# Final normalisation of each 1024-row group placed among the second layer's dense sums

**Trace summary.** One profiled execution on the slowest core, in us unless ns is written; L12 is line 12 of the kernel. 1 busy time (PEld: TensorE's weight loads), 2 busy tenths in 40 slices (PEclk: granted clock), 3 DMA queues, 4 the chain that ended last, 5 costly groups with the idle time before them and its releaser, 6 DMA issues. The chain is left out here.

```text
span 1772.4 us, 33379 instructions
## 1 busy us (share of the span) xinstructions
PE 1385.3 (78%) x12040; PEld 815.4 (46%) x12048; DVE 1115.8 (63%) x3588; ACT 705.7 (40%) x1254; POOL 973.9 (55%) x992
## 2 busy tenths in 40 slices
PE   4766775675965967948399899996995999999962
PEld 2444563554654645636255454443552444444431
DVE  3476777878878888887876745542434844353235
ACT  5989788496584865867300000001210000000026
POOL 1017757477476674775747725764760874675002
PEclk9887787787986978979699999997997999999985
DMA  8989999799797996997512201113441111111014
GB/s 345 417 351 404 394 409 397 292 395 379 284 398 270 391 385 264 405 348 319 192 30 79 62 16 44 49 52 82 121 105 32 44 47 43 41 49 43 1 52 138
DMA packets 102969, 362.02 MB, mean 204 GB/s; under 512 B 35104, under 2 KB 68640, under 8 KB 86432
## 3 DMA queue, kind: packets, MB, share of 16 engines
q1 hardware_dynamic: 62080, 287.85, 41.5%
q0 software_dynamic: 31264, 65.86, 12.6%
q10 hardware_dynamic: 9472, 6.29, 1.1%
HBM read 342.88 MB, written 17.04 MB: 203 GB/s over the span
## 5 line engine op out<-in xcount | busy, mean ns | idle before, releaser
L795 POOL DMA_INDIRECT sb_gathered<-in_x,sb_lists x584 | 602.6, 1032 | 407.0 <-issue 352.5
L731 ACT ACTIVATE sb_deg_junk<-sb_adj_rows,sb_deg_bias 128x1024 fp8e4<-128x1024 int32 x512 | 581.2, 1137 | 44.7 <-DMA sb_adj_rows<-in_adj 31.5
L222 PE MATMUL ps_bank<-sb_adj_rows,sb_feat_hi 128*128 128x512 fp8e4 x1392 | 417.8, 382 | 31.4 <-DVE sb_adj_rows L184 18.4
L222 PE MATMUL ps_bank<-sb_adj_rows,sb_feat_lo 128*128 128x512 fp8e4 x1392 | 416.9, 381 | 0.0
L555 PE MATMUL ps_bank<-sb_adj_rows,sb_row_pack 128*128 128x342 fp8e4 (+1 forms) x1536 | 295.3, 348 | 75.4 <-DMA sb_adj_rows<-in_adj 50.8
L184 DVE TENSOR_SCALAR sb_adj_rows<-sb_adj_t_bits 128x512 uint16<-128x512 uint16 x696 | 163.4, 304 | 217.8 <-PE ps_bank L222 211.1
L555 PEld LDWEIGHTS ps_bank<-sb_adj_rows,sb_row_pack 128*128 128x128 bf16 x1536 | 155.1, 106 | 172.3 <-issue 78.3
L222 PEld LDWEIGHTS ps_bank<-sb_adj_rows,sb_feat_hi 128*128 128x128 f16 x1392 | 136.0, 98 | 194.1 <-issue 22.1
L222 PEld LDWEIGHTS ps_bank<-sb_adj_rows,sb_feat_lo 128*128 128x128 f16 x1392 | 137.1, 98 | 166.9 <-issue 4.7
L331 POOL DMA_INDIRECT sb_gathered<-layer_out,sb_sum_work x146 | 150.4, 1030 | 96.2 <-issue 90.3
L331 POOL DMA_INDIRECT sb_gathered<-hidden_product,sb_sum_work x146 | 158.8, 1088 | 58.4 <-issue 43.3
(11 more groups left out here) (207 smaller groups left out, 1453.4 us busy)
## 6 DMA issues: line engine op xcount, KB each, us to landing
sb_adj_rows<-in_adj SPq DMA_DIRECT2D x128, 2048.0 KB
sb_gathered<-in_x,sb_lists POOLq DMA_INDIRECT x584, 7.7
sb_x1c<-layer_out SPq DMA_DIRECT2D x32, 256.0 KB, 2.9
layer_out<-sb_m_nat ACTq DMA_DIRECT2D x8, 512.0 KB, 13.1
out<-sb_hid POOLq DMA_DIRECT2D x16, 256.0 KB, 2.7
sb_gathered<-layer_out,sb_sum_work POOLq DMA_INDIRECT x146, 2.6
sb_gathered<-hidden_product,sb_sum_work POOLq DMA_INDIRECT x146, 2.6
sb_feat_hi<-in_x SPq DMA_DIRECT2D x8, 256.0 KB, 16.3
```

Of the source, the lines that this page charges most:

```text
L222: last = nc.tensor.matmul(bank[banks[g]][:, :], feat[:, u * ST + k, :], open_bits[n % OB][:, k, BPB * g:BPB * (g + 1), :].bitcast(fp8).rea ...
L731: a(nc.scalar.activation(deg_junk[c % 2][:, :], adj_rows[t % 2][:, c * DP:(c + 1) * DP], ACT.Square, bias=deg_bias[:, :], accum_out=deg_pa ...
L795: pool.indirect_dma_start(gathered[0:rows, G_AT[s] + n, :], None, x, bass.IndirectOffsetOnAxis(ap=lists[par][0:rows, s, k:k + 1], axis=0), ...
```

**Old kernel.**

- time, median of 3 runs: 1770.4 us (1768.53 to 1772.24)
- the profiled execution: its own time, and its span: 1773.98 us, 1772.4 us
- TensorE busy, matmul: 1385.3 us (78%)
- VectorE busy: 1115.8 us (63%)
- ScalarE busy: 705.7 us (40%)
- GpSimd busy: 973.9 us (55%)
- instructions: 33379

**Reference program.**

```python
def layer(h, w_self, w_neigh):
    neigh = A @ h
    return jax.nn.relu(h @ w_self.T + neigh @ w_neigh.T)

x = _layernorm(x + masked_row_max(x, adj))        # layer 0
h = layer(x, w_self_0, w_neigh_0)                 # 8192 x 256
out = _layernorm(x + layer(h, w_self_1, w_neigh_1), axis=-1)
```

**Change tried.** The last stage is dissolved into the block that computes the dense sums. Each group's relu, transposes, residual, moments, scaling and store are steps placed between TensorE's units, and between the opened bits on VectorE, in the order of groups 2, 3, 0, 4, 5, 6, 1, 7. The turns of the two gathered groups are placed in the same way, at units 21.5 and 41.6. The dense sums alternate between two pairs of PSUM banks instead of four; a third pair takes the gathered groups' turns, the fourth the final transposes. The stores are issued by SyncE instead of GpSimd. The old stage stays as a block of its own for the branch that isn't taken. After the last unit, TensorE's remaining steps are run at the end of `multiply_units`.

```diff
-        BANKS_OF = {"a": (0, 1, 0, 1, 0, 1, 2, 3, 0, 1), "b": tuple(p % 4 for p in range(NG - GB))}
+        BANKS_OF = {"a": (0, 1, 0, 1, 0, 1, 2, 3, 0, 1), "b": tuple(p % 2 for p in range(NG - GB))}
...
                 if not final:
                     last.then_inc(opened_used[layer], 1)
+            for _, what, *of in steps:
+                what(*of)
...
         def turned_sums(rnd, half):
-            return bank[4 + rnd % 2 * 2 + half][:, 0:GR // 2]
+            return bank[(4 + rnd % 2 * 2 if rnd < GB else 2) + half][:, 0:GR // 2]
...
+            FINAL_GROUPS = (GB, GB + 1, 0, GB + 2, GB + 3, GB + 4, 1, GB + 5)
+            FINAL = [c for g in FINAL_GROUPS for c in range(g * GR // CR, (g + 1) * GR // CR)]
+            def final_at(g):
+                return range(FINAL_GROUPS.index(g) * GR // CR, (FINAL_GROUPS.index(g) + 1) * GR // CR)
...
+                # SyncE
+                    def load(j):
+                        after(sync, residual_added, j - 1)
+                        sync.dma_start(x1c[j % 2][:, :, :], rows_of_chunk(x1_dram, FINAL[j])).then_inc(res_landed[j % 2], 16)
+                        load(0)
+                        load(1)
+                        for j in range(NC):
+                            if j + 2 < NC:
+                                load(j + 2)
+                            sync.wait_ge(out_ready, j + 1)
+                            sync.dma_start(rows_of_chunk(out, FINAL[j]), y[j % YB]).then_inc(out_stored[j % YB], 16)
...
+                # ScalarE
+                    def sums_complete(g):
+                        if g < GB:
+                            act.wait_ge(sums_taken, 2 * GB + 2 * g + 2)
+                        else:
+                            act.wait_ge(sums_read_v["b"], (g - GB + 1) * SB)
+                        for g in FINAL_GROUPS:
+                            sums_complete(g)
+                            for j in final_at(g):
+                                relu(j)
+                            for j in final_at(g):
+                                root(j)
+                            for j in final_at(g):
+                                scale_rows(j)
...
+                # VectorE
+                    def final_steps(g, place):
+                        j, k = final_at(g)
+                        return [(place, final_moments, j), (place + 0.3, final_moments, k), (place + 0.8, final_scales, j), (place + 0.8, final_scales, k)]
-                        steps += [(UNITS_TO["b"][part] + OB - 0.9, take_sums, dve, "b", part, add_self_term) for part in range(len(PARTS["b"]))]
+                        for part, (g, _, _) in enumerate(PARTS["b"]):
+                            steps.append((UNITS_TO["b"][part] + OB - 0.9, take_sums, dve, "b", part, add_self_term))
+                            steps += final_steps(g, UNITS_TO["b"][part] + OB + 0.2)
+                        for g, place in ((0, 25), (1, 45.1))[:GB]:
+                            steps.append((place, take_round, g))
+                            steps += final_steps(g, place + 1.2)
                         open_units(dve, "b", 1, steps)
-                        dve.wait_ge(sums_read_v["b"], len(PARTS["b"]) * SB)
-                        for g in range(GB):
-                            take_turned_sums(dve, v, GB + g, g, lambda rows, sums: v(nc.vector.tensor_tensor(rows, rows, sums, ALU.add)))
...
+                # TensorE
-                        multiply_units(pe, "b", [])
-
-                        pe.wait_ge(sums_read_v["b"], len(PARTS["b"]) * SB)
-                        for g in range(GB):
-                            turn_sums(pe, GB + g)
+                        def turn_round(g):
+                            after(pe, sums_taken, 2 * GB + 2 * g)
+                            turn_sums(pe, GB + g)
+                        def turn_final(j):
+                            pe.wait_ge(relu_ready, j + 1)
+                            after(pe, residual_added, j - 1)
+                            for s in range(CH):
+                                last = nc.tensor.transpose(bank[6 + j % 2][:, s * P:(s + 1) * P], relu_t[j % 2][:, s * P:(s + 1) * P], ident[:, :])
+                            last.then_inc(turned, 1)
+                        steps = [(21.5, turn_round, 0), (41.6, turn_round, 1)][:GB]
+                        for part, (g, _, _) in enumerate(PARTS["b"]):
+                            steps += [(UNITS_TO["b"][part] + 0.7 + 0.4 * n, turn_final, j) for n, j in enumerate(final_at(g))]
+                        for g, place in ((0, 22.9), (1, 42.9))[:GB]:
+                            steps += [(place + 0.4 * n, turn_final, j) for n, j in enumerate(final_at(g))]
+                        multiply_units(pe, "b", steps)
```

More of the change, by code:

```diff
@@ L1611, in add_self_term @@
                 return nc.vector.scalar_tensor_tensor(rows, sums, gm[:, 3:4], rows, ALU.mult, ALU.add)
-            with nc.Block() as block:
+            res_landed = [sem(f"res_landed{i}") for i in range(2)]
+            relu_ready = sem("relu_ready")
+            turned = sem("turned")
+            residual_added = sem("residual_added")
+            var2_ready = sem("var2_ready")
+            std2_ready = sem("std2_ready")
+            fin_own = sem("fin_own")
+            scales_ready = sem("scales_ready")
@@ new lines, in graph_max_then_sum_layers @@
+            out_ready = sem("out_ready")
+            YB = 4
+            NQ = NC // YB
+            y = [hid[i // 2][:, i % 2, :].rearrange("p (s d) -> p s d", d=D) for i in range(YB)]
+            out_stored = [sem(f"out_stored{i}") for i in range(YB)]
+            FINAL_GROUPS = (GB, GB + 1, 0, GB + 2, GB + 3, GB + 4, 1, GB + 5)
+            FINAL = [c for g in FINAL_GROUPS for c in range(g * GR // CR, (g + 1) * GR // CR)]
+            def final_at(g):
+                return range(FINAL_GROUPS.index(g) * GR // CR, (FINAL_GROUPS.index(g) + 1) * GR // CR)
@@ new lines, in graph_max_then_sum_layers, with _, relu, root @@
+            with nc.Block() as block:
+                @block.sync
+                def _(sync):
+                    def load(j):
+                        after(sync, residual_added, j - 1)
+                        sync.dma_start(x1c[j % 2][:, :, :], rows_of_chunk(x1_dram, FINAL[j])).then_inc(res_landed[j % 2], 16)
+                    with sync.If(general(sync) == 0):
+                        load(0)
[5 more added lines that the diff above has]
+                            sync.dma_start(rows_of_chunk(out, FINAL[j]), y[j % YB]).then_inc(out_stored[j % YB], 16)
+                        for i in range(YB):
+                            sync.wait_ge(out_stored[i], NC // YB * 16)
+                    with sync.Else():
+                        sync.nop()
+                @block.scalar
+                def _(act):
+                    def sums_complete(g):
[3 more added lines that the diff above has]
+                            act.wait_ge(sums_read_v["b"], (g - GB + 1) * SB)
+                    def relu(j):
+                        after(act, turned, j - 1)
+                        nc.scalar.activation(relu_t[j % 2][:, :], neigh_t[:, FINAL[j] * CR:(FINAL[j] + 1) * CR], ACT.Relu).then_inc(relu_ready, 1)
+                    def root(j):
+                        act.wait_ge(var2_ready, j + 1)
+                        nc.scalar.activation(std[j % 2][:, :], moments[j % 2][:, :, 1], ACT.Sqrt, bias=eps[:, :]).then_inc(std2_ready, 1)
+                    def scale_rows(j):
+                        act.wait_ge(scales_ready, j + 1)
+                        for s in range(CH):
+                            last = nc.scalar.activation(y[j % YB][:, s, :], y[j % YB][:, s, :], ACT.Identity,
+                                                        scale=rstd[j % 2][:, s:s + 1], bias=shift[j % 2][:, s:s + 1])
+                        last.then_inc(out_ready, 1)
+                    with act.If(general(act) == 0):
+                        for g in FINAL_GROUPS:
[6 more added lines that the diff above has]
+                                scale_rows(j)
+                    with act.Else():
+                        act.nop()
@@ L1636, in split, with take_round, final_moments, final_scales @@
                         dve.sem_inc(feat_ready["b"], 1)
+                    def take_round(g):
+                        take_turned_sums(dve, v, GB + g, g, lambda rows, sums: v(nc.vector.tensor_tensor(rows, rows, sums, ALU.add)))
+                    def final_moments(j):
+                        i = j % YB
+                        dve.wait_ge(turned, j + 1)
+                        dve.wait_ge(res_landed[j % 2], j // 2 * 16 + 16)
+                        after(dve, out_stored[i], j // YB * 16)
+                        v(nc.vector.tensor_tensor(y[i].rearrange("p s d -> p (s d)"), bank[6 + j % 2][:, 0:CR],
+                                                  x1c[j % 2][:, :, :].rearrange("p s d -> p (s d)"), ALU.add))
+                        v.wait()
+                        dve.sem_inc(residual_added, 1)
```

(151 more changed lines are left out.)

**Estimate beforehand.** TensorE bounds the dense sums, a chain of small VectorE and ScalarE steps the end. 1770.4 - 49 (tail) + 9 (transposes) + 3 (breaks) + 1 (stall) gave about 1734 us; predicted 1733 us, 1723 to 1746 in 8 of 10 cases.

**Effect.** Run time went down by 2.4%.

| | before | after |
|---|---|---|
| time, median | 1769.75 us (4 runs, 1768.53 to 1772.24) | 1727.26 us (4 runs, 1724.04 to 1731.09) |
| ratio, 95% interval | | 0.9759 (0.9735 to 0.9783) |
| span of the profiled execution | 1772.4 us | 1727.1 us |
| last dense sums taken, and from there to the end | 1704.1 us, 68.3 us | 1711.8 us, 15.3 us |
| VectorE busy in all | 1115.8 us | 1116.0 us |

The kernel is 42.5 us faster. No work has gone: VectorE (table) and ScalarE (705.7 us in both) are busy for as long as before. These are the slices of the profile's page, now 43.2 us each; ScalarE's work, which stood in the last slice and a half, is spread under the run of nines, and TensorE's clock no longer ends low.

The account below looks back on a forecast made before the run.

Parts of the forecast that it names:

- TensorE is the limit in the dense sums: Dense sums: TensorE busy all 100 us of a stretch at clock 1.00, VectorE 46 us, ScalarE none.
- The tail shrinks from 68.3 to 19 us: From last sums taken to the end: seven of eight groups leave, only the last group's chunks stay, 49 us less.
- The pair of chunks: Last group's two chunks in the new tail: 7.5 us from first relu to first scaling, then 3.2 us of scaling.
- the block boundaries: New tail: boundaries between blocks, now standing behind the work, were allowed about 3 us.
- TensorE pays 9 us for 72 transposes: Dense stream: 56 final transposes and 16 turns go between units at 0.12 us each, adding 9 us.
- 3 us for 16 breaks: Dense stream: 16 interruptions by inserted transposes were to cost TensorE 3 us more.
- 1 us of stall at group 1: Tightest place in the dense sums: group 1's relu must wait for group 6's scaling; 1 us allowed.
- The gathered sums arrive in time: Gathered sums are loaded at 1501 and 1626 us, before the units where they are turned, near 1519 and 1658 us.
- The other side: Dense stream: TensorE waits about 3 us at each of 14 chunks, clock falls, ends near 1777 us; slower given 0.03.

**Why the prediction was right.**

The main cause of the measured 42.5 us is the overlap. The relu, transposes, moments and scaling of seven of the eight groups had run in the open, 68.3 us from the last taken sums to the end, on engines that took turns; now they run under dense sums that leave VectorE half idle and ScalarE idle, and 15.3 us remain. The same steps put back behind the dense sums took 1789.2 us, and in the old stage's order 1766.8 us, against 1727.3 us for the change, so most of the gain is the place. In the traces, from the first dense matmul to the end, the kernel before takes 404.2 us, the steps put back in the old order 401.4 and the change 359.1. The place gives 42 us of these 45 as measured, and 36 if 6 us that passed idle at the end of the kernel with the steps put back are not charged to it; the rest, 3 to 9 us, is the form of the code with the early turns of the gathered groups (with those turns alone the kernel took 1767.4 us, against 1770.3 us for the kernel before beside it).

Point by point:

- **TensorE is the limit in the dense sums, VectorE and ScalarE have room.** Right. TensorE stays busy all 300 us from 1400 to 1700 at clock 1.00, while VectorE's busy time there rises from 123.8 to 157.2 us and ScalarE's from 0 to 34.4 us. Between two insertions 244 dense matmuls take 52.66 us, 215.8 ns each, with no gap before or behind, so whatever is inserted must be paid. By the Trainium skill ("TensorE: Matmul & The Clock Gate", section "Wait — 56ns, not 53.3ns?") a matmul of 512 columns at the full clock follows the one before it after 215.7 ns; the trace agrees.
- **The tail shrinks from 68.3 to 19 us.** Right in kind, measured 15.3 us. The pair of chunks took 6.5 us from relu to scaling instead of the 7.5 allowed, the scaling 3.2 us as forecast, and the end 5.6 us against 5.3 before. Of the 3 us allowed for the block boundaries that now stand behind the work, only these 0.3 us were found: 2.7 too many.
- **TensorE pays 9 us for 72 transposes and 3 us for 16 breaks.** The first number was near: 56 final ones and 16 turns lengthened the stream, from its first matmul to the last taken sums, by 7.9 us (335.9 to 343.8), 0.11 us each against 0.12 assumed. The second was wrong, and the term furthest off: a break cost nothing, the pieces of the stream follow one another without a gap. Doing each final transpose three times made the stream 12.2 us longer and the kernel 11.7 us slower, so the price is the transposes' length and nothing besides.
- **1 us of stall at group 1.** Not found. The relu of group 1 had to wait for the scaling of group 6 (ended at 1669.1 us) and for its own sums (taken at 1669.3). It was issued at 1669.4 us and done at 1670.5, its first transpose came at 1674.2: the step was placed with 3.7 us to spare.
- **The gathered sums arrive in time.** Right. The load of the second one is issued at 1630.6 us and its turn runs at 1664.0.
- **The other side: late answers would make TensorE wait about 3 us a chunk and lose its clock.** Did not happen. There is no wait of TensorE on relu or banks inside the stream, and the clock stays at 1.00; the only wait is behind it, 2.7 us before the last group's transposes.

The mechanism was right and the forecast of 1733 us is 6 us above the measured 1727.3. The single terms were off by more than that. Its three allowances for things that might get in the way, 3 us of boundaries, 3 us of breaks and 1 us of stall, were 7 us together and came to 0.3 us; the pair of chunks and the transposes were each about 1 us too dear. All these errors point the same way and add up to 9 us: the terms promised a gain of 36 us, and the two traces show 45.3. That the number missed by only 6 us is partly luck, as the medians of this comparison differ by less than the traces, 42.5 us; in a second series of runs of the same two kernels the medians differed by 46.0 us.

What stays open: why the kernel with all steps put back in the old order needed 11.4 us from its last scaling to the end of the span, where all the other traces show 5.3 to 6.2 us; what the move of the stores from GpSimd to SyncE is worth, which no run changes alone; and what shifts the start of the dense sums from execution to execution (1361.9 us in one, 1368.2 us in another). Single traces are therefore compared from the first dense matmul on, where two of the changed kernel agree to 0.1 us.

**What to carry to other kernels.**

Where one engine fills a stage and a later stage is a relay between the others, cost the move as two separate numbers: what leaves the tail (all but the last item of the relay, here 53 us) and what the full engine must take in (here 72 transposes, 7.9 us). The order of the moved steps need not be a good pipeline of its own: the order used here costs 10 us a group in the open and nothing under the dense sums, as long as each answer arrives before the full engine reaches its step. In this kernel the breaks cost nothing where the operands were ready, so check instead, step by step, that the answer is due earlier than its place.

**What the runs showed of the hardware.**

- A switch between the dense matmuls (fp8 moving, 16-bit stationary) and fp32 transposes costs TensorE nothing that shows: 0.44 us for four, 0.87 for eight, 1.31 for twelve, and the dense stretch behind starts at once. A single transpose is listed at 273 ns, yet it takes up only 109 ns of the stream: most of its listed time runs beside its neighbours. By the Trainium skill ("TensorE: Matmul & The Clock Gate", "Part 4: PE-mode transpose") a 128x128 transpose of bf16 takes about 275 ns in one kernel's context, most of it access latency; the listed 273 ns of the fp32 ones here agree.
- The granted clock held at 1.00, 2.4 GHz, through all the insertions. With the same transposes behind the dense sums, where TensorE worked 13.8 of 77.3 us, it was 0.50, 1.2 GHz. Four of them in the last stage of the kernel before (mean clock 0.57) keep TensorE busy for 1.11 us from first start to last end, four between the units for 0.60 us. The move took the transposes out of the low clock as well.
